# A graph recommender: the accumulator cleared by ScalarE instead of GpSimd, and the first chunk's first value plane made by VectorE instead of GpSimd

### What does this kernel compute?

```python
N, DIM, B, L, LAYERS, N_EDGES = 12501, 128, 1024, 50, 2, 150000
h = emb                                   # [N, 128]
acc = emb
for _ in range(LAYERS):
    h = jax.ops.segment_sum(adj_val[:, None] * h[adj_col], adj_row, num_segments=N)
    acc = acc + h
graph_item_embs = acc / (LAYERS + 1)
combined = graph_item_embs[items] + item_features[items]
...                                       # a gated sum over each session's 50 places
scores = select @ _l2norm(graph_item_embs).T      # [1024, 12501]
```

### What was edited?

ScalarE writes zeros to `acc` at its own start, once three small constants are there, and GpSimd no longer does. The 60 multiplications that make the first chunk's `v1` plane move from GpSimd into VectorE's sequence for a unit, between the two index planes; GpSimd's loop, its semaphore and TensorE's wait on it go.

```diff
-            for v in (colf, row_s, val_s, acc):
+            for v in (colf, row_s, val_s):
                 pool.memset(v, 0.0).then_inc(s_clear, 1)
 
-            def perm_turn(i, h):
-
-                e, at = slice(0, EP), bass.ds(i * PTURN + h * PW, PW)
-                pool.wait_ge(s_q, i * PR + h + 1)
-                pool.tensor_tensor(ohv[e, h, 0:P, :], ohq[e, h], v1[e, at].unsqueeze(1).to_broadcast([EP, P, PW]),
-                                   ALU.mult).then_inc(s_pp, 1)
-            loop(pool, CHUNKS[0] // PTURN, lambda i: [perm_turn(i, h) for h in range(PR)])
...
                 dve.tensor_tensor(ohi[e, n, 0:P, :], ohq[e, n], each(lo), ALU.mult)
+                if k == 0:
+                    dve.tensor_tensor(ohv[e, n, 0:P, :], ohq[e, n], each(v1), ALU.mult)
                 dve.tensor_tensor(ohi[e, n, P:2 * P, :], ohq[e, n], each(hi), ALU.mult).then_inc(s_pd, 1)
...
                 pe.wait_ge(s_pa, unit_base[k] + i + h + 1)
-                if k == 0:
-                    pe.wait_ge(s_pp, i + h + 1)
...
+            act.wait_ge(s_cz, 3)
+            act.activation(acc, zero_b[:, 0:1].to_broadcast([P, ACCW]), ACT.Copy).then_inc(s_clear, 1)
             act.wait_ge(s_wt, 1)
             act.activation(g1_t[:], ps_app[0][:, 0, 0:P], ACT.Copy).then_inc(s_wtc, 1)
```

More of the change, by code:

```diff
@@ L249, in build @@
         s_pa = sem("perm_values")
-        s_pp = sem("perm_values_pool")
         s_pm = sem("perm_matmuls")
```

### What did one profiled run look like?

One profiled execution on the slowest core, in us unless ns is written; L12 is line 12 of the kernel. 1 busy time (PEld: TensorE's weight loads), 2 busy tenths in 40 slices (PEclk: granted clock), 3 DMA queues, 4 the chain that ended last, 5 costly groups with the idle time before them and its releaser, 6 DMA issues.

```text
span 4375.3 us, 84283 instructions
## 1 busy us (share of the span) xinstructions
PE 3120.2 (71%) x20541; PEld 2678.8 (61%) x20542; DVE 3393.9 (78%) x10546; ACT 1531.2 (35%) x4534; POOL 2878.9 (66%) x2832
## 2 busy tenths in 40 slices
PE   4959966994898589865456655666666554697888
PEld 3858966994888489765455555555555553354544
DVE  7979998999899899976677777877666666465665
ACT  3948934990796189300000000000000004454543
POOL 2467666767566756677577777777777774776640
PEclk9979997997999799998788888888888887798999
DMA  0001111111111111141331111111111113589983
GB/s 10 0 23 50 44 44 31 45 43 37 38 44 41 35 39 44 44 117 53 103 103 52 53 52 53 53 52 53 53 52 53 53 53 90 52 107 125 136 131 146
DMA packets 150477, 263.19 MB, mean 60 GB/s; under 512 B 48559, under 2 KB 101086, under 8 KB 145086
## 3 DMA queue, kind: packets, MB, share of 16 engines
q0 software_dynamic: 88000, 180.40, 21.1%
q1 hardware_dynamic: 32290, 64.70, 3.9%
q10 hardware_dynamic: 29916, 14.86, 1.2%
HBM read 195.73 MB, written 64.05 MB: 59 GB/s over the span
## 4 chain that ended last, share of the span: by engine, by line
POOL 31%; DVE 22%; issue 18%; PE 16%; DMA 8%; DVEq 3%; POOLq 1%; ACT 1%; ACTq 0%; SPq 0%
POOL arena L531 28%; DVE arena L758 6%; DMA scores<-arena 5%; PE ps_app L1093 4%; POOL arena L547 4%; PE ps_val L1055 3%; DVE arena L598 3%; DVE arena L726 3%; DVE arena L683 3%; PE ps_idx L1052 2%; PE ps_rank L1027 2%; PE ps_app L1137 2%; DVE arena L688 2%; DVE arena L594 1%; DVEq L726 1%
## 5 line engine op out<-in xcount | busy, mean ns | idle before, releaser
L1093 PE MATMUL ps_app<-arena 128*128 x11520 | 1658.1, 305 | 827.9 <-SPq L435 403.5
L1093 PEld LDWEIGHTS ps_app<-arena 128*128 128x128 f32 x11520 | 1550.0, 216 | 932.9 <-issue 930.2
L531 POOL DMA_INDIRECT arena<-in_emb,arena x1175 | 1285.4, 1094 | 593.9 <-issue 346.9
L758 DVE TENSOR_TENSOR arena<-arena,ps_app 128x256 f32 x2880 | 1186.1, 412 | 501.3 <-PE ps_app L1093 476.7
L531 POOL DMA_INDIRECT arena<-h_rows,arena x1175 | 1118.8, 952 | 394.4 <-issue 392.6
L726 DVE TENSOR_SCALAR arena<-iota_r,arena 128x256 f32<-128x256 f32 x2880 | 1194.6, 416 | 116.0 <-issue 107.2
L1240 ACT ACTIVATE arena<-arena 125x128 bf16<-125x128 bf16 x3360 | 1071.0, 569 | 130.5 <-DVE arena L681 129.9
L1282 ACT ACTIVATE arena<-arena 128x128 f32 x70 | 20.6, 295 | 1869.6 <-ACTq L1275 1868.2
L1055 PE MATMUL ps_val<-arena 125*128 125x288 bf16 x3600 | 640.2, 286 | 0.0
L547 POOL DMA_INDIRECT arena<-combined_rows,idx x400 | 387.4, 969 | 198.1 <-issue 117.3
L1052 PE MATMUL ps_idx<-arena 125*128 125x288 bf16 x2400 | 495.2, 287 | 19.3 <-ACT arena L1240 18.8
(11 more groups left out here) (195 smaller groups left out, 2336.4 us busy)
## 6 DMA issues: line engine op xcount, KB each, us to landing
scores<-arena SPq DMA_DIRECT2D x32, 1280.0 KB, 16.5
arena<-in_emb,arena POOLq DMA_INDIRECT x1175, 2.5
arena<-h_rows,arena POOLq DMA_INDIRECT x1175, 2.5
scores<-arena SPq DMA_DIRECT2D x8, 1130.5 KB, 21.2
arena<-combined_rows,idx POOLq DMA_INDIRECT x400, 14.9
h_rows<-arena SPq DMA_DIRECT2D x1, 6272.0 KB, 23.6
combined_rows<-arena SPq DMA_DIRECT2D x7, 896.0 KB, 8.7
arena<-in_emb ACTq DMA_DIRECT2D x6, 896.0 KB
```

What stands on the lines that cost most here:

```text
L531: pool.indirect_dma_start(out=gath[:, at:at + D], out_offset=None, in_=table[:, :], in_offset=bass.IndirectOffsetOnAxis(ap=idx_s[:, TG0[k] ...
L758: ins = dve.tensor_tensor(part, part, ps_app[n][:, u, :], ALU.add)
L1093: ins = pe.matmul(ps_app[b][:, u, r * P:r * P + P], hot[:, b, u, r * P:r * P + P], gath[:, bass.ds(offs[u], D)], start=True, stop=True)
```

### What were the times without the change?

| what | value |
|---|---|
| median of 3 runs | 4379.95 us (4369.09 to 4387.27) |
| the profiled execution's own time | 4377.08 us |
| its span in the trace | 4375.3 us |
| mean granted TensorE clock, as a share of full speed | 0.889 |
| busy: PE, DVE, POOL, ACT | 71%, 78%, 66%, 35% |
| chain that ended last: POOL, DVE, issue, PE | 31%, 22%, 18%, 16% |
| all value planes on ScalarE, L1240: 3360 instructions | 1071.0 us busy |
| the first chunk's `v1` planes on GpSimd, L502: 60 instructions | 67.6 us busy, 1127 ns each |

### What did the forecast say?

Until the second chunk is ranked nothing overlaps VectorE's work, so its savings there were taken as the whole kernel's: 10.6 us (clear) + 4 us (plane) = about 15 us, giving 4365 us, between 4352 and 4377.

### Did it help?

New time over old: 0.9966, so close to no change.

| | before | after |
|---|---|---|
| median | 4379.54 us | 4365.12 us |
| lowest to highest, 19 runs each | 4369.09 to 4387.27 us | 4357.30 to 4370.97 us |
| ratio, 95% interval | | 0.9966 (0.9960 to 0.9973) |
| span of the profiled execution | 4375.3 us | 4361.8 us |

What follows compares the result with a forecast made beforehand.

Steps and rivals of the forecast that it cites:

- The clear: At the start, VectorE's cast, held by GpSimd's four clears, ends some 10.6 us earlier without the accumulator's clear; gain 10.6 us.
- ScalarE's clear would be hidden: At the start, ScalarE's clear, even at 15 us, ends long before the first sum of the histogram.
- The plane: First chunk's permutation: one-hots give back about 0.76 us a unit, the plane costs about 0.65; 60 x 0.06 = 4 us gained.
- the limit: First chunk's permutation: VectorE's unit falls to about 2.5 us, so ScalarE's eight planes, 2.55 us, become the limit.
- 8 us if ScalarE could go faster: First chunk's permutation: gain of 8 us instead of 4 if ScalarE can go faster.
- the one-hots were slow because of GpSimd: First chunk's permutation: the four one-hots take 1.69 us beside GpSimd's plane and 0.93 us where it doesn't run.
- The prediction's strongest way to a slower kernel: First chunk: L683 slow for another reason, 0.65 us added to 60 units, kernel 4408 us; slower by over 0.5%: chance 0.06.
- The sum, 15 us: Whole kernel: 10.6 us at the start plus 4 in the first chunk's permutation, about 15 us or 0.34%.
- nothing later in the kernel is touched: After the first chunk's permutation: sorting of the other chunks and the gathers keep their order; no change in time counted.
- The range: Whole kernel: predicted time between 4352 and 4377 us, around 4365 us.
- the change would stay within 0.5%: Whole kernel: time within 0.5% with a chance of 0.74; faster by over 0.5% 0.2, slower by over 0.5% 0.06.

### Why was the prediction right, and where its steps missed?

**The main cause: GpSimd no longer holds VectorE up at two places at the front, and most of the gain comes from the clear.** The kernel is 14.4 us faster (4379.54 to 4365.12 us). Beside the experiments the kernel before took 4377.53 us. With the clear alone moved to ScalarE the kernel was 10.6 us faster than that (interval of the ratio 0.9965 to 0.9985). With the plane alone moved to VectorE it was 3.0 us faster (0.9983 to 1.0001, which holds no gain at all). Together that is 13.6 us: the parts add up within their intervals.

**The clear: forecast 10.6 us, right.** The forecast was that VectorE's first cast is held by GpSimd's clears and comes free earlier by the length of the accumulator's. Before, a cast of 128x128 elements on VectorE took 13.41 us, from 7.26 us until GpSimd's four clears were done; after, it takes 1.67 us, and VectorE's first scan starts at 23.88 us instead of 34.55. That ScalarE's clear would be hidden also held: it takes 10.66 us and ends at 14.09 us, long before the ranking needs ScalarE or TensorE.

The Trainium skill, "SBUF — State Buffer", section "SBUF: two separate sides", says that VectorE and GpSimd share a pair of ports under a lock that one instruction keeps for its whole length. The trace agrees that VectorE stands while GpSimd clears (13.41 us), but before, the hold reached over more than one instruction: the cast started during the first of four clears and ended only behind the last, though GpSimd passed from clear to clear three times. With three clears left, it ended 1.67 us after its start, at 8.93 us, when the third clear had begun 0.13 us earlier (8.80 to 10.18 us).

**The plane: forecast 4 us, measured 7.0 us in its stage; the step that failed is the limit.** The first chunk's permutation takes 60 units of 4 columns each, and the prediction had VectorE's time for a unit fall from 2.61 to about 2.5 us. It fell to 2.43: the four one-hots went from 1.69 to 0.91 us, and the added plane costs 0.60 us against 0.65 forecast. But it then named ScalarE as the next limit, at 8 x 0.319 = 2.55 us. That was a mean over instructions that partly waited for VectorE: before, ScalarE's 480 planes of this stage kept it busy for 156.7 us, 2.61 us a unit, which is VectorE's own pace. In the kernel after they kept it busy for 147.3 us, 2.46 us a unit. The limit is TensorE, also at 2.46 us: it has no idle time from 90 to 230 us of the kernel after. With two of the three value planes left out in the first chunk, VectorE stood idle for 29.5 us of the stage, in 54 of its 60 units, and the stage still took 152.2 us, against 153.3 after the change and 160.4 before. The prediction's other figure, 8 us if ScalarE could go faster, doesn't follow from its own 2.5 us for VectorE, which gives 60 x 0.11 = 6.6.

**That the one-hots were slow because of GpSimd was right, and was shown, not only argued.** With the kernel after plus GpSimd making the same plane into a tile that nobody reads, the four one-hots took 1.68 us again, the stage 196.2 us, and the kernel 4405 us. The prediction's strongest way to a slower kernel, in which the one-hots stay slow and the plane is added to them, came to 4408 us: this run, with GpSimd's work kept beside VectorE's longer sequence, bears that price out.

The Trainium skill, "SBUF — State Buffer", section "Who interferes with whom", gives that it is casts and operations of one tensor with a scalar, among others, that can meet GpSimd on the shared ports. The trace agrees for the two kinds seen here: the cast (13.41 against 1.67 us) and the one-hots (1.69 against 0.91 us).

**The sum, 15 us, came out right by luck: two misses in it nearly cancel.** At the point where edges start to be applied the kernel is 18.3 us ahead (333.4 to 315.1 us), 3 us more than forecast, mostly because the plane gave 7 and not 4. At the end 14.4 us are left (by the interval 11.8 to 17.5). So the step that nothing later in the kernel is touched was not borne out: by the medians 4 us of the gain were lost behind that point, and 18.3 lies just outside the interval, though the front's times differ by about 1 us between traces. In the profiled executions the remainder after it was 4041.9 us before, 4046.7 after, and between 4032 and 4045 in the four experiments, with no order by how long the front was. Two stretches of the kernel after are the longer ones, and the one between them is 5.0 us shorter. One is the beginning of applying, up to the third scan: 327.0 us against 324.3. TensorE's granted clock is lower there in the first 20 us, as the windows show, before and then after (window, its us, then busy us and instructions of PE, PEld, DVE, ACT, POOL; granted clock as a share of full speed; DMA):

```profile
333.40:343.40 10.00, 6.36 (x32) 5.47 (x33) 10.00 (x35) 6.85 (x23) 7.75 (x8) 0.74 0.16 47
343.40:353.40 10.00, 10.00 (x80) 9.37 (x78) 8.69 (x30) 10.00 (x35) 7.68 (x8) 0.92 0.18 53
```

```profile
315.13:325.13 10.00, 5.59 (x28) 4.27 (x29) 10.00 (x35) 6.84 (x23) 7.75 (x8) 0.64 0.18 47
325.13:335.13 10.00, 10.00 (x75) 9.07 (x73) 7.55 (x26) 9.66 (x33) 7.68 (x8) 0.85 0.21 55
```

TensorE has done 103 matmuls of these 20 us after, and 112 before. By the granted shares it spent about 10 of the 20 us at the lower of its two levels (1.2 and 2.4 GHz) after and about 7 before; in the 20 us ahead of them the share was 1.00 in both, with TensorE busy for 17.6 us. Over all six traces this stretch is the longer, the more of its first 20 us were granted at the lower level: 323.2 us with about 3 us there (the kernel with an extra plane on GpSimd), 323.6 and 324.3 us with about 7 (planes left out, and before), 325.4, 326.5 and 327.0 us with about 10 (clear alone, plane alone, and after). No experiment set the clock, so that it is the cause is not shown. The other stretch is the storing of the scores at the end, 532 against 525 us, which in the profiles of the experiments was 523 to 525.

What took these few us, and whether they come with the plane's move, stays open. The medians point that way: with the clear alone moved 10.7 us were gained at the front and 10.6 measured at the end, with the plane alone moved 7.4 at the front and 3.0 at the end. But the last interval holds both no gain and 7.4 us.

**The range** (4352 to 4377 us) and the view that the change would stay within 0.5% held.

### What carries over to other kernels?

Where one VectorE instruction of ordinary size takes as long as something on GpSimd, look for what GpSimd writes or reads at that time: here a 128x128 cast of 13.41 us and one-hots of 1.69 instead of 0.91 us were both GpSimd's doing. Moving work from GpSimd onto the busy VectorE can then shorten VectorE's own sequence, here by 0.78 us won for 0.60 us paid. When sizing such a gain, compare the next engines at their own pace, taken from a stretch in which they wait for nothing: three engines stood within 0.03 us of each other here, and the gain ended at TensorE's 2.46 us.

### What did the runs show of the hardware that was not expected?

VectorE's cast did not end between GpSimd's clears when the long clear of the accumulator stood fourth in the row (held 13.41 us, in the kernel before and in the one with the plane alone moved), but it ended early in the last when only three short ones were there (1.67 us, in the kernel after and with the clear alone moved); why is open. ScalarE clears 12,544 words on each partition in 10.66 us from a broadcast bfloat16 zero, about as fast as GpSimd did it (10.54 us). It holds VectorE up by nothing that the trace shows: VectorE's instructions of 125x240 elements take 0.28 us beside ScalarE's clear, as they do in the kernel with the plane alone moved, where ScalarE clears nothing.
